# Cross attention of a decoder layer: narrower score matmuls on compact keys, routing and norms by pairs of tiles, and the shared expert started earlier

## The chip, the cores and the metric

The kernel runs on one core of a Trainium2 chip, written for its engines one by one: TensorE (PE in the profile), VectorE (DVE), ScalarE (ACT), GpSimd (POOL) and SyncE (SP, which issues transfers). The metric is the device time of one launch in microseconds (us), lower is better.

## The reference

One decoder layer over 32 sequences of 64 tokens, 2048 tokens of width 256, all in float32:

```python
x = layernorm(x + self_attention(x))        # 16 heads of 16, causal, ALiBi, tanh cap 30
x = layernorm(x + cross_attention(x, ctx))  # 32 query heads of 8, 8 key/value heads of 8, 64 context rows
x = layernorm(x + moe(x))
# cross attention, per sequence and query head h of key head k = h // 4
w = softmax(q[h] @ ctx[k].T / sqrt(8)); out[h] = w @ ctx[k]
# moe: 64 experts of 176, each token goes to 6
scores = softmax(x @ gate_w.T); topk_w, topk_ids = top_k(scores, 6); topk_w /= sum(topk_w) + 1e-20
routed = sum over the 6 of topk_w * down(silu(gate(x)) * up(x)); shared = down_s(silu(gate_s(x)) * up_s(x))
```

In cross attention the queries are the rows of x themselves, and keys and values are both the context rows, so there is no projection.

## The kernel before

The 2048 tokens are 16 tiles of 128 rows (two sequences each). The program has five stages in a row: query, key and value projections and self attention; cross attention; the rest of the shared expert with the tables of blocks; the routed experts, 132 blocks of 128 rows whose weights stream through a ring of eight slots (`wring`); and the sum with the last norm. There is no scheduler: each engine's order is written out by hand, and semaphores join them (`wait_ge` waits, `then_inc` signals).

In cross attention the loop `tiles(engine, cross_step, ...)` runs over the tiles. For a tile each engine has these steps. TensorE: `scores(i, r, c)` for the two chunks c of 128 columns, `turn` (eight transposes of the probabilities), `values` (16 small products with the context), the transposes of x before and after, the router's logits, and two products with `sel` that count how many earlier tokens chose an expert. VectorE: `softmax_in` (maximum L1128, subtraction L1130, once for each chunk), the context's division, sum and statistics (L1191 to L1217), and routing of the tile before (L1182 to L1221) and of the one before that (L1148 to L1170). ScalarE: `cross_exp` and `cross_evict` (PSUM to SBUF). GpSimd: `norm` (Newton steps for the reciprocal root), and six indirect transfers a tile that put the rows where their experts read them (L510). Engines take their instructions strictly in order, so a wait holds all that stands behind it.

The keys of a tile lie in `xkeys[r]`, a buffer of 128 rows by 16 heads by 128 tokens for each chunk that is zero except for each head's eight rows. So one product over 128 rows gives eight heads at once, 512 columns wide: `mm(ps[t, 2*c+q, :], x1T[:, r, c, t], xkeys[r][:, c, 8*q:8*(q+1), t])`, four a chunk. SP loads 16 pieces of keys for each tile.

After the 16th tile come `shared_up` (L849), `shared_down` (L920), `shared_product` on VectorE (L1297), and on VectorE the tables: `table_counts`, `table_prefix`, `table_ends`, and two `table_column`. GpSimd then sends eight pad runs (L529) that fill each expert's last block. ScalarE fetches the first blocks' rows only when scatters and pad runs have landed.

## Time and profile before

| | us |
|---|---|
| median of 3 runs | 829.66 (827.72 to 833.67) |
| the profiled execution, its own time | 829.64 |
| its span, first to last instruction | 827.9 |
| TensorE busy | 737.6 |
| VectorE busy | 530.9 |
| GpSimd busy | 390.9 |
| ScalarE busy | 268.9 |

The own time of the profiled execution is 1.7 us over its span and the same as the median, so a change of the span can be read as a change of the time. Busy time is summed over the whole program, whose stages have different limits, so it names no bound by itself. TensorE's granted clock was 0.925 of full speed as a mean.

### The profile page before, as it was taken

Reading aid. Unit: us, or ns where it says so; the run is one execution under the profiler, and the core shown is the slowest. Engines: PE = TensorE matmul, PEld = TensorE weight load, DVE = VectorE, ACT = ScalarE, POOL = GpSimd, SP = SyncE. Lnnn points to the kernel's source line nnn. Section 1 sums busy time; section 2 is a strip of 40 time slices with the busy share of each in tenths; the row PEclk is TensorE's granted clock in tenths of the full one; section 3 lists DMA queues with packets and bytes.
Section 4 is the critical chain, followed back from the end, with each engine's and each line's share of the span. In section 5 each row is a group of like instructions: output and inputs, shape, how many; then the busy total and the mean of one; then the engine's idle time right before and its main releaser. Section 6 shows DMA issues by size and latency. Waiting matters only on the chain.

```text
span 827.9 us, 20257 instructions
## 1 busy us (share of the span) xinstructions
PE 737.6 (89%) x5065; PEld 482.3 (58%) x5066; DVE 530.9 (64%) x1742; ACT 268.9 (32%) x559; POOL 390.9 (47%) x473
## 2 busy tenths in 40 slices
PE   6979988888889887779889999999999999998683
PEld 3557745455656565345466666666666666665431
DVE  7357776878787887473256666666666666665346
ACT  2446756343444443201112222222222222222103
POOL 3411342265656566670025555555555555554300
PEclk9999999886787677699999999999999999999897
DMA  8970001021212126357048888898898989987393
GB/s 268 295 244 21 4 6 35 17 97 68 101 68 94 66 93 221 129 197 309 8 101 193 197 195 188 182 203 188 181 201 197 195 197 197 192 184 156 59 391 115
DMA packets 86366, 125.29 MB, mean 151 GB/s; under 512 B 12225, under 2 KB 63921, under 8 KB 85170
## 3 DMA queue, kind: packets, MB, share of 16 engines
q0 software_dynamic: 25536, 41.96, 24.8%
q1 hardware_dynamic: 39314, 62.01, 24.2%
q10 hardware_dynamic: 21472, 20.77, 8.8%
q8 instruction: 23, 0.38, 0.2%
q14 instruction: 21, 0.17, 0.1%
HBM read 71.59 MB, written 50.74 MB: 148 GB/s over the span
## 4 chain that ended last, share of the span: by engine, by line
PE 37%; DMA 31%; DVE 11%; SPq 9%; issue 7%; ACT 4%; POOL 0%; DVEq 0%; ACTq 0%; POOLq 0%
DMA big<-in_wdn 29%; PE ps L816 7%; SPq L404 5%; PE ps L849 4%; PE ps L837 4%; PE ps L734 4%; PE ps L825 3%; SPq L383 3%; PE ps L920 2%; PE ps L774 2%; PE ps L790 2%; ACT prob L608 2%; PE ps L744 1%; PE ps L961 1%; PE ps L759 1%
## 5 line engine op out<-in xcount | busy, mean ns | idle before, releaser
L541 POOL DMA_INDIRECT acc_d<-reg_q,toks x132 | 204.8, 1551 | 209.1 <-DVE reg_q L1368 132.9
L961 PE MATMUL ps<-big,reg_q 128*128 x528 | 179.5, 463 | 1.1 <-DVE reg_q L1336 1.1
L980 PE MATMUL ps<-big,reg_q 88*128 x528 | 137.1, 381 | 0.6 <-ACT reg_q L685 0.6
L980 PEld LDWEIGHTS ps<-big,reg_q 88*128 88x128 f32 x528 | 98.7, 190 | 38.6 <-issue 11.0
L510 POOL DMA_INDIRECT rows_d<-x_sb,slot x96 | 94.9, 988 | 30.5 <-issue 28.7
L961 PEld LDWEIGHTS ps<-big,reg_q 128*128 128x128 f32 x528 | 90.6, 192 | 29.6 <-issue 1.8
L1336 DVE COPY reg_q<-ps 128x256 f32<-128x256 f32 x132 | 56.0, 424 | 70.2 <-PE ps L951 46.2
L685 ACT ACTIVATE reg_q<-ps 88x256 f32<-88x256 f32 x132 | 50.0, 379 | 156.3 <-PE ps L971 111.9
L1368 DVE TENSOR_SCALAR reg_q<-ps,wcol 128x256 f32<-128x256 f32 x132 | 63.8, 483 | 29.5 <-PE ps L980 28.6
L689 ACT ACTIVATE reg_q<-ps 128x176 f32<-128x176 f32 x132 | 41.8, 317 | 124.1 <-PE ps L961 124.1
L1355 DVE TENSOR_TENSOR reg_q<-reg_q,ps 128x176 f32<-128x176 f32 x132 | 44.3, 336 | 38.5 <-ACT reg_q L689 38.2
L971 PE MATMUL ps<-ident,reg_q 128*88 128x128 f32 x264 | 55.5, 292 | 13.6 <-DVE reg_q L1355 6.3
L837 PEld LDWEIGHTS ps<-cbuf,prob 128*64 128x64 f32 x1024 | 45.7, 178 | 24.7 <-ACT prob L608 12.3
L971 PEld LDWEIGHTS ps<-ident,reg_q 128*88 128x88 f32 x264 | 21.8, 123 | 59.6 <-DVE reg_q L1355 53.0
L837 PE MATMUL ps<-cbuf,prob 128*64 128x18 f32 x1024 | 46.3, 239 | 8.5 <-ACT prob L608 8.5
L951 PE MATMUL ps<-ident,reg_q 128*128 128x128 f32 x264 | 50.5, 274 | 0.6 <-DVE xT_sb L1301 0.6
L849 PE MATMUL ps<-reg_v,wsgu_sb 128*128 128x512 f32 (+1 forms) x96 | 45.6, 627 | 2.6 <-DVE reg_v L1297 1.2
L1128 DVE TENSOR_REDUCE xmax<-ps 128x16 f32<-128x1024 f32 x32 | 39.1, 1221 | 11.6 <-PE ps L816 10.2
L602 ACT ACTIVATE reg_v<-reg_v 128x1024 f32<-128x1024 f32 x32 | 33.7, 1052 | 28.2 <-DVE reg_v L1130 28.2
L816 PE MATMUL ps<-xT_sb,x1T 128*64 128x512 f32 x128 | 42.0, 790 | 0.4 <-DVE reg_v L1130 0.4
L825 PE MATMUL ps<-ident,reg_v 128*128 128x128 f32 x256 | 42.0, 319 | 0.0
L608 ACT ACTIVATE prob<-ps 128x1024 f32<-128x1024 f32 x32 | 32.7, 1023 | 25.5 <-PE ps L825 25.5
(214 smaller groups left out, 1075.4 us busy)
## 6 DMA issues: line engine op xcount, KB each, us to landing
big<-in_wgu SPq DMA_DIRECT2D x64, 352.0 KB
reg_q<-rows_d ACTq DMA_DIRECT2D x134, 136.0 KB
big<-in_wdn SPq DMA_DIRECT2D x64, 176.0 KB
acc_d<-pad SPq DMA_DIRECT2D x68, 128.0 KB, 2.2
reg_v<-acc_d SPq DMA_DIRECT2D x8, 512.0 KB, 8.3
big<-acc_d SPq DMA_DIRECT2D x8, 512.0 KB, 7.8
cbuf<-xval POOLq DMA_DIRECT2D x16, 144.0 KB, 2.1
acc_d<-reg_q,toks POOLq DMA_INDIRECT x132, 4.6
```

The costliest lines, as they stand in the source:

```text
L510: g.indirect_dma_start(out=rows_d[:, :], out_offset=bass.IndirectOffsetOnAxis(ap=slot[:, 8 * j + k:8 * j + k + 1], axis=0), in_=x_sb[:, j, ...
L541: g.indirect_dma_start(out=acc_d[:, :], out_offset=bass.IndirectOffsetOnAxis(ap=toks[:, q:q + 1], axis=0), in_=y_sb[:, q, :], in_offset=No ...
L816: last = mm(ps[t, 2 * c + q, :], x1T[:, r, c, t], xkeys[r][:, c, 8 * q:8 * (q + 1), t], start=True, stop=True)
L825: last = pe.transpose(ps[:, 4 + n // 4, (n % 4) * P:(n % 4 + 1) * P], xprob[:, r, c, n * P:(n + 1) * P], ident[:])
L837: last = mm(ps[b * S:(b + 1) * S, 6, (8 * c + n) * 18:(8 * c + n + 1) * 18], xpT[:, c, n * P + b * S:n * P + (b + 1) * S], xvr[:, r, b, k, :],
L849: last = mm(ps[0:m, SBANK[f] + u, :], wsgu_sb[:, k, u * SF + f0:u * SF + f0 + m], x2T[:, k, bass.ds(n * N512, N512)], start=(k == 0), stop ...
L951: last = pe.transpose(ps[:, r, c * P:(c + 1) * P], xg[:, q, c * P:(c + 1) * P], ident[:])
L961: last = mm(ps[:, 2 + r, 0:2 * F], xgT[:, r, c * P:(c + 1) * P], wring[:, bass.ds(w_slot * W_SLOT + c * 2 * F, 2 * F)], start=(c == 0), st ...
L971: last = pe.transpose(ps[0:FH, 4 + r, c * P:(c + 1) * P], act[:, r, c * FH:(c + 1) * FH], ident[:])
L980: last = mm(ps[:, 6 + r, 0:D], actT[0:FH, r, c * P:(c + 1) * P], wring[0:FH, bass.ds(slots[0] * W_SLOT + WGU + c * D, D)], start=(c == 0), ...
L1336: v.tensor_copy(xgT[:, r, :], ps[:, r, 0:D]).then_inc(b_xgT, 1)
L1368: v.tensor_scalar(y_sb[:, q, :], ps[:, 6 + r, 0:D], wcol[:, q:q + 1], None, ALU.mult).then_inc(b_y, 1)
```

## The change

1. **Scores.** The heads are laid out by groups of 32 rows. `scores(i)` issues 16 products a tile, each over 32 rows, 64 output rows and 256 columns, whose zero-filled keys now take four heads in place of eight. The four row groups write four PSUM banks, the two sequences two halves of the output rows. Keys of eight tiles lie in SBUF at once (`xkeys[half]`), loaded by 32 transfers a half; the second half lies in `reg_qk`, which GpSimd zeroes when self attention's scores are done. The run-time loop is gone: all 16 tiles are written out.
2. **Order in a tile.** All of a tile's scores are one step. VectorE does both chunks' softmax in a row, then the context of the tile before, then routing.
3. **Pairs.** Router logits, choice of experts (`choose`), ranks, places (`place`), the norm (`norm`, now `newton_group` on two tiles) and the transposes of x2 run once for two tiles. `choose` works on the exponentials without dividing by their sum; the 0/1 marks are added up by three halvings in place of one reduction. The rows of x2 are scaled on ScalarE in place (`x2_rows`), where before VectorE scaled them and ScalarE copied.
4. **Copies left out.** `xvr` (a GpSimd transfer a tile), `x1r`, `x2r`, `x2Tr` and the logits' copy are gone: the operands are read where they lie.
5. **Shared expert.** Its twelve `shared_up` units use two pairs of banks in turn, those of the scores, and the first ones stand between the last tiles' steps.
6. **Weights.** The first four experts' weights load from tile 8 on, the other four after tile 16's scores. The pad run's source moves to the projection weights' buffer.

```diff
+        XK = XG * HT
+        xkeys = [[a.rearrange("p (q t) -> p q t", q=XG) for a in homes]
+                 for homes in ((wring[:, 0:XK], xT_sb[:, :, :].rearrange("p c t -> p (c t)")),
+                               (reg_qk[:, 0:XK], reg_qk[:, XK:2 * XK]))]
...
-        pad_run = reg_qk[:, 2 * KC * T - PR * ROW:]
+        pad_run = w_all[:, :]
...
+            def keys(half):
+                for g in range(RG):
+                    for q in range(XG):
+                        at = slice(g * 32 + q * XD, g * 32 + (q + 1) * XD)
+                        for c in range(KC):
+                            sp.dma_start(xkeys[half][c][at, q, :], key_rows[g, :, c, half * HT:(half + 1) * HT]).then_inc(xk_in[half], 16)
...
+            sp.wait_ge(xs_mm, NT // 2)
+            for e in range(WS // 2):
+                weights(e, e)
+            sp.wait_ge(xs_mm, NT)
+            for e in range(WS // 2, WS):
                 weights(e, e)
...
+            pool.wait_ge(sc_mm, NT)
+            g.memset(reg_qk[:, :], 0.0).then_inc(xz[2], 1)
...
+            def norm(n):
+                of = slice(n * GT, (n + 1) * GT)
+                pool.wait_ge(xn_stat, (n + 1) * GT)
+                newton_group(g, Steps(pool, xn_steps, n, GROUP_STEPS), cmv[:, of, :], crs[:, of], cnm[:, of], stmp[:, :, 0:GT], False)
+                pool.sem_inc(xn_rs, 1)
...
+            norm(0)
+            norm(1)
+            for n in range(2, NG):
+                scatter((n - 2) * GT)
+                norm(n)
+                scatter((n - 2) * GT + 1)
+            for j in range((NG - 2) * GT, NT):
+                scatter(j)
...
+            def x2_rows(n):
+                sc.wait_ge(xn_rs, n + 1)
+                for j in range(n * GT, (n + 1) * GT):
+                    a.activation(x_sb[:, j, 0:D], x_sb[:, j, 0:D], ACT.Identity, bias=cnm[:, j:j + 1],
+                                 scale=crs[:, j:j + 1]).then_inc(x2_done, 1)
...
+            for i in range(NT + 1):
+                if i >= 1:
+                    cross_evict(i - 1, 0)
+                    cross_evict(i - 1, 1)
+                if i == 1:
+                    for j in range(NT - GROUP, NT):
+                        scale_row(j)
+                if i + 1 < NT:
+                    cross_rows(i + 1)
+                if i % 2 and i >= 3:
+                    x2_rows(i // 2 - 1)
+                if i < NT:
+                    cross_exp(i, 0)
+                if i % 2 and i >= 3:
+                    x2_columns(i // 2 - 1)
+                if i < NT:
+                    cross_exp(i, 1)
+                if i % 2 and i >= 3:
+                    logit_exp(i // 2 - 1)
...
+            def scores(i):
+                pe.wait_ge(x1_ev, i + 1)
...
+                wait(pe, xs_sub, 2 * i)
+                for c in range(KC):
+                    for g in range(RG):
+                        rows = slice(g * 32, (g + 1) * 32)
+                        for b in range(2):
+                            t = slice(b * S, (b + 1) * S)
+                            at = i % (NT // 2) * P + b * S
+                            last = mm(ps[t, g, c * XG * S:(c + 1) * XG * S], x1T[rows, i % 2, c, t],
+                                      xkeys[i // (NT // 2)][c][rows, :, at:at + S], start=True, stop=True)
+                last.then_inc(xs_mm, 1)
...
+            for i in range(NT):
+                if i >= 1:
+                    turn(i - 1, 0)
+                    scores(i)
+                    turn(i - 1, 1)
+                    if i >= 6 and i % 2 == 0:
+                        pe.wait_ge(rk_free, (i - 4) // 2)
+                    values(i - 1, 0)
+                if i + 1 < NT:
+                    if i >= 4 and i % 2 == 0:
+                        pe.wait_ge(lg_exp, (i - 2) // 2 * GT)
+                    cross_rows(i + 1)
+                if i >= 1:
+                    if i >= 5 and i % 2:
+                        ranks((i - 5) // 2)
+                    values(i - 1, 1)
+                if i >= 3 and i % 2:
+                    n = (i - 3) // 2
+                    pe.wait_ge(xp_ev, i * 2)
+                    x2_columns(n)
+                    pe.wait_ge(x1_ev, min(i + 2, NT))
+                    logits(n)
+            pe.wait_ge(xs_sub, 2 * NT)
+            turn(NT - 1, 0)
+            shared_up(0)
+            turn(NT - 1, 1)
+            pe.wait_ge(rk_free, NG - 2)
+            values(NT - 1, 0)
+            values(NT - 1, 1)
+            shared_up(1)
             pe.wait_ge(xc_free, NT)
...
+            ranks(NG - 2)
+            shared_up(2)
+            pe.wait_ge(xp_ev, 2 * NT)
+            x2_columns(NG - 1)
+            pe.wait_ge(lg_exp, (NG - 1) * GT)
+            logits(NG - 1)
+            shared_up(3)
+            shared_down(0)
+            pe.wait_ge(rk_free, NG - 1)
+            ranks(NG - 1)
+            shared_up(4)
+            shared_up(5)
+            shared_up(6)
...
+            shared_up(7)
+            shared_up(8)
+            shared_up(9)
             pe.wait_ge(tb_row, 2)
...
+            shared_down(2)
+            shared_up(10)
+            shared_up(11)
+            shared_down(3)
...
+                marked = rt.start(v.tensor_tensor(hot, ei[:].unsqueeze(1).unsqueeze(1).to_broadcast([P, GT, TOPK, NE]),
+                                                  choice.unsqueeze(3).to_broadcast([P, GT, TOPK, NE]), ALU.is_equal))
...
+                third = TOPK // 2
+                halved = rt.start(v.tensor_tensor(halfhot, hot[:, :, 0:third, :], hot[:, :, third:, :], ALU.add))
...
+                rt.then(v.tensor_tensor(sel[:], halfhot[:, :, 0, :], halfhot[:, :, 1, :], ALU.add))
+                v.tensor_tensor(sel[:], sel[:], halfhot[:, :, 2, :], ALU.add).then_inc(sel_in, 1)
...
+            for i in range(NT):
+                cross_softmax(i)
+                if i >= 1:
+                    cross_context(i - 1)
+                if i >= 5 and i % 2:
+                    place((i - 5) // 2)
+                if i >= 4 and i % 2 == 0:
+                    choose((i - 4) // 2)
+                if i >= 3 and i % 2:
+                    logit_max((i - 3) // 2)
+            cross_context(NT - 1)
+            choose(NG - 2)
+            shared_product(0)
+            shared_product(1)
+            place(NG - 2)
+            logit_max(NG - 1)
+            shared_product(2)
+            choose(NG - 1)
+            shared_product(3)
+            shared_rows(0)
+            place(NG - 1)
             t = Steps(ve, c_dve, 0, 200)
                 t.then(v.tensor_scalar(cols[:, 2 + c:3 + c], cols[:, 2 + c:3 + c], float(PAD_ROW), None, ALU.add))
...
             table_counts()
-            shared_product(0, 0)
+            shared_product(4)
             end = pre[table_prefix()]
-            shared_product(0, 1)
+            shared_product(5)
             table_ends(end)
-            shared_product(0, 2)
             table_column(end, 0)
-            shared_step(0)
+            shared_product(6)
             table_column(end, 1)
-            shared_step(1)
+            shared_rows(1)
+            ve.sem_inc(tb_cols, 1)
+            shared_product(7)
+            shared_product(8)
             table_out()
-            shared_step(2)
-            shared_step(3, more=False)
+            shared_product(9)
+            shared_rows(2)
+            shared_product(10)
+            shared_product(11)
+            shared_rows(3)
```

TensorE, one tile in the middle of cross attention. `big,x1T` are scores, `ident,reg_v` the turn, `cbuf,prob` values, `gw_sb` logits, `sel` the counts. Before:

```order
L816 MATMUL ps<-big,x1T 64x512 x4
L866 MATMUL ps<-ident,x1r 128x128 x2
L825 MATMUL ps<-ident,reg_v 128x128 x8
L876 MATMUL ps<-sel,tri 128x64
L877 MATMUL ps<-sel,ones 128x64
L816 MATMUL ps<-big,x1T 64x512 x4
L837 MATMUL ps<-cbuf,prob 64x18 x16
L893 MATMUL ps<-ident,vbuf 128x128 x2
L825 MATMUL ps<-ident,reg_v 128x128 x8
L901 MATMUL ps<-gw_sb,vbuf 128x64 x2
L837 MATMUL ps<-cbuf,prob 64x18 x16
```

After, an odd tile; `xval,prob` are values and `ident,x_sb` transposes of x:

```order
L805 MATMUL ps<-ident,reg_v 128x128 x8
L791 MATMUL ps<-big,x1T 64x256 x16
L805 MATMUL ps<-ident,reg_v 128x128 x8
L820 MATMUL ps<-xval,prob 64x18 x16
L774 MATMUL ps<-ident,x_sb 128x128 x2
L851 MATMUL ps<-sel,tri 128x64
L848 MATMUL ps<-sel,ones 128x64
L851 MATMUL ps<-sel,tri 128x64
L848 MATMUL ps<-sel,ones 128x64 x2
L820 MATMUL ps<-xval,prob 64x18 x16
L831 MATMUL ps<-ident,x_sb 128x128 x4
L840 MATMUL ps<-gw_sb,reg_v 128x64 x4
```

The two score steps of four 512-column products became one step of 16 products with 256 columns; the four rows with `sel`, the four transposes of x2 and the four logit products stand in odd tiles alone.

VectorE, the same stage, from one tile's softmax on. Before:

```order
L1128 TENSOR_REDUCE xmax<-ps 128x16
L1130 TENSOR_TENSOR reg_v<-ps,xmax 128x1024
L1141 TENSOR_SCALAR vbuf<-res,lmv,lrs 128x256
L1148 TENSOR_TENSOR pos<-ps,off 128x64
L1149 TENSOR_TENSOR off<-off,ps 128x64
L1128 TENSOR_REDUCE xmax<-ps 128x16
L1130 TENSOR_TENSOR reg_v<-ps,xmax 128x1024
L1155 TENSOR_TENSOR reg_q<-reg_q,pos 128x384
L1161 COPY logit<-ps 128x64
L1164 TENSOR_REDUCE slotf<-reg_q 128x6
L1167 TENSOR_REDUCE lmax<-logit 128x1
L1170 CAST slot<-slotf 128x6
```

After, an odd tile behind its softmax (context of the tile before, then `place` and the maximum of the logits):

```order
L1143 RECIPROCAL xrec<-ps 128x32
L1145 TENSOR_TENSOR reg_q<-ps,xrec 128x256
L1148 TENSOR_TENSOR x_sb<-reg_q,x_sb 128x256
L1150 BN_STATS cstats<-x_sb 128x6
L1152 BN_AGGR cmv<-cstats 128x2
L1193 TENSOR_TENSOR pos<-ps,off 128x128
L1196 TENSOR_TENSOR off<-off,ps 128x64
L1197 TENSOR_TENSOR reg_q<-reg_q,pos 128x768
L1198 TENSOR_REDUCE slotf<-reg_q 128x12
L1200 CAST slot<-slotf 128x2x6
L1156 TENSOR_REDUCE lmax<-ps 128x2
L1158 TENSOR_SCALAR lnmax<-lmax 128x2
```

Work on 384 columns for each tile became work on 768 for each second tile, and nothing of the routing stands between the two halves of a softmax any more.

TensorE, the end of cross attention. Before:

```order
L837 MATMUL ps<-cbuf,prob 64x18 x16
L876 MATMUL ps<-sel,tri 128x64
L877 MATMUL ps<-sel,ones 128x64
L849 MATMUL ps<-reg_v,wsgu_sb 128x512 x4
L893 MATMUL ps<-ident,vbuf 128x128 x2
L901 MATMUL ps<-gw_sb,vbuf 128x64 x2
L849 MATMUL ps<-reg_v,wsgu_sb 128x512 x4
L876 MATMUL ps<-sel,tri 128x64
L877 MATMUL ps<-sel,ones 128x64
L849 MATMUL ps<-reg_v,wsgu_sb 96x512 x4
L849 MATMUL ps<-reg_v,wsgu_sb 128x512 x4
L920 MATMUL ps<-wsd_sb,reg_v 128x256 x12
```

After:

```order
L805 MATMUL ps<-ident,reg_v 128x128 x8
L861 MATMUL ps<-reg_v,wsgu_sb 128x512 x4
L805 MATMUL ps<-ident,reg_v 128x128 x8
L820 MATMUL ps<-xval,prob 64x18 x32
L861 MATMUL ps<-reg_v,wsgu_sb 128x512 x4
L851 MATMUL ps<-sel,tri 128x64
L848 MATMUL ps<-sel,ones 128x64
L851 MATMUL ps<-sel,tri 128x64
L848 MATMUL ps<-sel,ones 128x64 x2
L861 MATMUL ps<-reg_v,wsgu_sb 96x512 x4
L831 MATMUL ps<-ident,x_sb 128x128 x4
L840 MATMUL ps<-gw_sb,reg_v 128x64 x4
```

Three `wsgu_sb` units now stand ahead of the last pair's x2 transposes and logits, one of them ahead of the last tile's values.

## Rows read from the trace of the kernel before

**Rows 1.** Busy time by stage: stretch, length, busy of each engine, clock, DMA share, GB/s.

```profile
119.12:316.50 197.38, 172.60 (x1548) 111.78 (x1548) 159.04 (x404) 89.56 (x159) 109.49 (x209) 0.79 0.20 68
...
418.95:765.00 346.05, 337.36 (x1533) 229.12 (x1534) 217.61 (x897) 88.72 (x255) 195.48 (x126) 1.00 0.86 187
```

**Rows 2.** The chain that ended last, two tiles apart: start, us, what.

```profile
217.40 2.56 PE ps L816 x8
244.69 2.54 PE ps L816 x8
```

**Rows 3.** Busy time in two neighbouring stretches of cross attention, columns as in rows 1.

```profile
219.00:232.00 13.00, 12.63 (x98) 8.95 (x95) 10.04 (x30) 5.00 (x10) 7.81 (x12) 0.50 0.24 86
232.50:245.50 13.00, 10.60 (x116) 6.79 (x117) 11.16 (x31) 6.99 (x12) 8.58 (x15) 1.00 0.25 86
```

**Rows 4.** Timeline, TensorE at half and at full clock: start, us, engine, line, what.

```profile
222.00 1.92 PE L825 MATMUL ps<-ident,reg_v 128*128 128x128 f32 x8
223.71 0.96 PE L901 MATMUL ps<-gw_sb,vbuf 128*128 128x64 f32 x4
225.03 1.90 PE L837 MATMUL ps<-cbuf,prob 128*64 128x18 f32 x32 [0.37 <-ACT prob L608]
226.76 3.66 PE L816 MATMUL ps<-xT_sb,x1T 128*64 128x512 f32 x8
...
234.59 1.06 PE L837 MATMUL ps<-cbuf,prob 128*64 128x18 f32 x32
235.85 1.04 PE L825 MATMUL ps<-ident,reg_v 128*128 128x128 f32 x8
```

**Rows 5.** Self attention: a stretch, columns as in rows 1; then the timeline of its scores.

```profile
80.00:100.00 20.00, 20.00 (x483) 15.20 (x482) 16.11 (x33) 14.41 (x21) 9.81 (x29) 1.00 0.02 4
...
69.83 0.69 PE L759 MATMUL ps<-tilt_q,tilt_k 32*64 32x256 f32 x16
70.31 0.72 PE L765 MATMUL ps<-big,reg_q 32*64 32x128 f32 x32
```

**Rows 6.** Groups by line, 140 to 320 us: busy us, mean ns, idle before.

```profile
L1130 DVE TENSOR_TENSOR reg_v<-ps,xmax 128x1024 f32<-128x1024 f32 x27 | 33.1, 1224 | 0.9
L1128 DVE TENSOR_REDUCE xmax<-ps 128x16 f32<-128x1024 f32 x27 | 33.0, 1221 | 6.7 <-PE ps L816 5.3 <-DVE off L1149 0.7 <-DVE vbuf L1141 0.4
L602 ACT ACTIVATE reg_v<-reg_v 128x1024 f32<-128x1024 f32 x28 | 29.4, 1052 | 25.1 <-DVE reg_v L1130 25.1
L510 POOL DMA_INDIRECT rows_d<-x_sb,slot x69 | 67.9, 983 | 21.1 <-issue 21.1
L1164 DVE TENSOR_REDUCE slotf<-reg_q 128x6 f32<-128x384 f32 x13 | 7.0, 542 | 0.0
```

**Rows 7.** Timeline, first and last of a context's five VectorE steps.

```profile
133.90 0.36 DVE L1191 RECIPROCAL xrec<-ps 128x32 f32<-128x32 f32 x1 [2.75 <-PE ps L837]
...
135.90 0.18 DVE L1217 BATCH_NORM_AGGREGATE lmv<-lstats 128x2 f32<-128x6 f32 x1
```

**Rows 8.** Timeline, GpSimd: first and last of sixteen Newton steps for four tiles.

```profile
117.51 0.19 POOL L118 TENSOR_SCALAR stmp<-smv 128x4 f32<-128x4 f32 x1 [3.95 <-DVE smv L1103]
...
121.78 0.23 POOL L126 TENSOR_SCALAR snm<-snm 128x4 f32<-128x4 f32 x1
```

**Rows 9.** The chain that ended last, in the shared expert.

```profile
381.72 5.19 PE ps L920 x24
386.92 6.88 PE ps L849 x16
```

**Rows 10.** Stretches of the third stage, columns as in rows 1.

```profile
324.50:344.50 20.00, 14.08 (x92) 10.50 (x93) 8.93 (x33) 2.96 (x7) 12.65 (x25) 0.50 0.61 208
...
384.00:388.00 4.00, 4.00 (x17) 2.94 (x16) 1.27 (x3) 0.00 (x0) 0.00 (x0) 1.00 0.97 398
```

**Rows 11.** Timeline, the last pad run on GpSimd, and the experts' first work.

```profile
373.72 0.96 POOL L529 DMA_INDIRECT rows_d<-big,pad_at  x1 [0.30 <-issue]
...
418.95 0.63 PE L951 MATMUL ps<-ident,reg_q 128*128 128x128 f32 x4 [0.61 <-DVE xT_sb L1301]
```

693 lines of the change are left out of this document (272 added, 421 removed).

## The prediction

> **What bounds the kernel now.** I read the busy time by stage first [rows 1]. The change touches cross attention (119 to 316.5 us) and what lies between it and the routed experts (from 419 us). The experts' stage (346 us) keeps its code, its 132 blocks and a busy TensorE, so I carry it over unchanged. The question is when the experts start: now at 418.95 [rows 11].
>
> The chain of waits shows the period of cross attention: the same score step comes back after 244.69 - 217.40 = 27.3 us, two tiles, 13.65 each [rows 2]. Neighbouring tiles differ in one thing, TensorE's granted clock [rows 3]: 0.50 (1.2 GHz) in one, 1.00 (2.4 GHz) in the next. In the slow one TensorE is busy 12.6 of 13 us and VectorE 10.0; in the fast one 10.6 against 11.2. So there is no single bound: TensorE sets the pace at half clock, a handing to and fro with VectorE at full clock. That a fast tile is no shorter than a slow one says that the in-order waits cost as much as either engine.
>
> **TensorE's part.** Its prices at full and half clock are 1.04 and 1.92 us for a turn of eight transposes, 1.06 and 1.90 for a values step; two logit products take 0.96 at half clock, and one chunk's four score products 3.66, so 7.3 a tile [rows 4]. The new scores have no row in cross attention, but self attention has the same form: eight products over 32 rows with 256 columns start at 69.83 and the next line starts at 70.31, 0.48 us for eight [rows 5]. Sixteen are 0.96 plus some 0.2 until the last has ended: 1.15 at full clock, 2.1 at half. For two tiles (the eight single transposes of x and x2 are one more turn; counts and logits together 3.8 at half clock, 2 at full):
> half clock: 5 x 1.92 + 4 x 1.90 + 2 x 2.1 + 3.8 = 25.2; full clock: 5 x 1.04 + 4 x 1.06 + 2 x 1.15 + 2 = 13.7.
>
> The Trainium skill ("TensorE: Matmul & The Clock Gate", Part 3, the measured speedups) gives four row groups at once 3.07 times the speed of one, not 4. By that the step would be some 0.3 us dearer, an estimate that adds 5 us in 16 tiles; the row, of the same form, is what I use.
>
> **VectorE's part.** A softmax is two reductions of 1.22 and two subtractions of 1.22: 4.9 us a tile, unchanged [rows 6]. The context's five steps run from 133.90 to 136.08 when nothing stands between them [rows 7]: 2.1 now, since the interleaving that filled their gaps is gone. Routing: 384 elements cost 0.54 and 1024 cost 1.22 [rows 6], so 768 cost 0.95. `choose` has one such step, 0.55 for the halves, two adds of 128 columns near 0.3, and a dozen small ones at 0.15 to 0.25: 4.1, and 4.6 with the gaps between dependent steps. `place` has two steps of 0.95 and three small ones: 2.8. The logits' maximum and its sign: 0.5. An even tile takes 4.95 + 2.1 + 4.6 = 11.65, an odd one 4.95 + 2.1 + 2.8 + 0.5 = 10.35, two tiles 22.0.
>
> **Who waits.** At full clock I follow an odd tile from the start of its softmax. The exponential of chunk 0 ends at 2.45 + 1.05 + 0.05 = 3.55 [rows 6]. TensorE, waiting for `sel` until that start, does the counts (1.2), values (2.4), then x2's transposes, logits until near 5.8, the turn (6.9) and the next scores (8.0): ready before VectorE is free at 10.35. In an even tile the scores must wait for the softmax to end at 4.95 and are ready at 6.2, against 11.65. So at full clock VectorE bounds, 22.0 us for a pair. At half clock TensorE's 25.2 bounds; overlaps at the ends of steps take a little off, hand-overs put it back.
>
> GpSimd: twelve scatters for a pair at 0.98 + 0.31 = 1.29 [rows 6] are 15.5, and Newton's sixteen steps 4.5 [rows 8]: 20.0, hidden under 22, with 2 us to spare. The norm's result is wanted about 6.5 us after it can start, by ScalarE's `x2_rows`, behind which `cross_exp` is queued, and TensorE's turn behind that. Hidden in the steady state, bare at tile 3: there VectorE's free time is short and I count 10.7 for the tile, not 6.7.
>
> The key transfers move from 16 a tile to 64 in all, under self attention or far ahead of tile 8: nothing. The dropped copies ran on ScalarE and GpSimd, which are not the bound: nothing by themselves. The earlier weights have 100 us before they are used: nothing.
>
> **The clock.** TensorE will now stand idle for 8 of 22 us when the clock is full, half of it in one piece, at the wait for `sel`. Before, it stood idle 2.4 of 13 us ahead of a fall and was back after a slow tile in which it was busy 97% of the time [rows 3]. The Trainium skill (the same page, Part 1) says that the throttled state is the default and activity releases it; that speaks against a change that takes TensorE work away, and taken alone it gives the second case below. I take the clock to be low for 65% of cross attention, more than the half of now, because idle time grows in the fast tiles while a slow pair is still bound by TensorE. A pair is then 22.0 + 0.65 x 3.2 = 24.1, call it 24.2 with hand-overs.
>
> **Cross attention.** The first scores move ahead of the last output product, about 1 us earlier than 119.12 [rows 1]: 118. Tiles 0 to 3 without routing: a tile is softmax 4.95 and scores 1.15, or softmax and context 6.7 to 7.0: 6.2 + 7.8 (ScalarE scales the last self-attention rows here) + 6.7 + 10.7 gives 149.4 for the start of tile 4. Eleven tiles more, 5.5 x 24.2 = 133.1: the last softmax starts at 282.5, not near 314.
>
> **From there to the experts.** Half of what was spent here before: an up unit costs 6.88 / 2 = 3.44 and a down step 5.19 [rows 9]; twelve and four are 62.1. The last tiles' turns, values, transposes and counts are 11 more. TensorE waits three times: about 5 for the last context and `choose`, 4 before the first rows of `shared_down` (VectorE is in the second `choose`), and 8 while both table columns stand ahead of `shared_rows(1)`. Together 90 after the last softmax's start at full clock. With the first ten microseconds of TensorE work at half clock, as 324.5 to 344.5 shows it now [rows 10], it is 98.5. I take 95. A second chain runs beside it: GpSimd has six tiles' scatters (46 us), a norm and eight pad runs (10) left, hence ends near 70, and the pad runs' transfers kept the DMA engines at 0.97 until 388, 13 us after the last issue at 374.7 [rows 10, 11]. With 4 us for the experts' first rows that is 88: hidden, by a few us.
>
> Sum: 282.5 + 95 = 377.5 against 418.95, 41.4 us less. The profiled execution took 829.64, with a median of 829.66, so the forecast is **788 us**.
>
> **Rivals.**
> The clock stays low all through cross attention. For it: the idle pieces above. Against it: TensorE becomes busy without a break at half clock, which brought the clock back each time before. A pair is 25.6, the stage ends at 149.4 + 5.5 x 25.6 = 290.2, plus 98.5: 388.7, hence 799 us.
> The clock is mostly high. Self attention, with the same small scores, had a clock of 1.00 [rows 5]; but TensorE was busy without a break there. Then 149.4 + 5.5 x 22.2 = 271.5, plus 90: 361.5, hence 772 us.
> A wait takes the old one's place: `x2_rows` waits for the norm behind six scatters, and holds `cross_exp`, in every odd tile as in tile 3. Its price is tile 3's excess, 3 to 4 us a pair, since part of it is VectorE's slack: 5.5 x 3 = 16.5, hence 805 us.
> Slower: the row groups don't run side by side. Then the scores cost what they cost before, 7.3 at half clock [rows 4]; a pair at half clock costs 25.2 + 2 x 5.2 = 35.6, and with the clock low throughout the experts start at 149.4 + 196 + 98.5 = 444, hence 854 us. It decides from a pair of 31 us on. Self attention's rows speak against it [rows 5].
> That it doesn't do what it says: the stage is held by VectorE's and ScalarE's waits that are not in my sum, and only the tail gains. With 27.3 kept for a pair the experts start at 149.4 + 150 + 95 = 394.5: 805 us, still faster, because tiles 0 to 3 no longer pay for routing in their shadow.
>
> **How the numbers follow.** Forecast 45%, clock low 20%, clock high 15%, held by the norm or by unlisted waits 14%, slower 4%, and 2% for an end within 1%. The range 768 to 808 takes in all but the last two and the outer edges of the others. Within 1% is about what a measurement here can tell from no change, 821 to 838. Faster by more than 1%: 93%.
>
> **What the new profile would show.** Two tiles apart in the chain: 24 us (22 at full clock, 25 to 26 at half). Scores near 1.15 us at a clock of 1.00. VectorE busy over 85% of cross attention. The third softmax starts about 14 us after the first. TensorE's longest waits on `sel`. The experts' first transposes near 377, and 346 us from there to 765's counterpart. The prediction fails if `cross_exp` is found late behind `x2_rows`, if the scores take over 2 us at full clock, or if the pad runs land after the last `shared_down`.

## The result and the profile after

The changed kernel took 780.44 us (median of four runs, 776.08 to 787.46), beside 830.82 for the kernel before: a ratio of 0.940, 95% interval 0.936 to 0.945. The forecast was 788, with 768 to 808 as its range. The profiled execution took 783.63 us, its span 781.9. Four of the executions traced below (norm on VectorE, two passes, idle products, four edits) were slow ones, over 1.5% above the fastest of their kernel.

The stages after, in the columns of [rows 1]: cross attention up to the last tile's softmax, from there to the experts' first work, the experts' blocks to their last product.

```profile
118.28:271.47 153.19, 121.19 (x1796) 97.21 (x1798) 128.40 (x258) 80.71 (x121) 93.72 (x174) 0.80 0.23 73
271.47:366.45 94.98, 79.90 (x368) 49.48 (x366) 49.37 (x154) 19.90 (x34) 57.51 (x79) 0.93 0.48 181
366.45:738.65 372.20, 355.58 (x1584) 240.73 (x1584) 224.00 (x923) 92.11 (x264) 201.92 (x131) 0.98 0.82 177
```

[Rows 1] was cut at other places: its first stretch ends inside the last tile's softmax and its third, at 765.00, before the last blocks. The places that match 271.47 and 738.65 (the last product's end) are in the kernel before:

```profile
312.60 1.21 DVE L1128 TENSOR_REDUCE xmax<-ps 128x16 f32<-128x1024 f32 x1
784.46 1.13 PE L980 MATMUL ps<-big,reg_q 88*128 x4 [0.56 <-ACT reg_q L685]
```

So the last softmax starts 41.1 us earlier, the stretch behind it shrank from 106.4 to 95.0, and the experts' blocks take 372.2 instead of 366.6. The experts start at 366.45 instead of 418.95 [rows 11], 52.5 us earlier, but the span is only 46.0 shorter: from their start to the end it is 415.45 us now and was 408.95. So three numbers want a reason: the last softmax at 271.47 (forecast 282.5), the 95.0 us behind it (forecast 95), and the 6.5 us that the experts lost.

**A pair of tiles.** Two neighbouring stretches, each from the start of one softmax to the next, an even tile (context, `choose`) and then an odd one (context, `place`, the logits' maximum):

```profile
195.18:204.91 9.73, 8.13 (x156) 6.60 (x156) 9.49 (x24) 5.76 (x8) 7.59 (x11) 1.00 0.28 103
204.91:217.36 12.45, 9.16 (x95) 7.25 (x96) 9.28 (x18) 5.49 (x11) 9.05 (x19) 0.62 0.16 57
```

Against [rows 3] both engines have lost work. In the even tile VectorE is busy for 9.5 of 9.7 us. In the odd one it does as much (9.3) and still 12.45 us pass, with TensorE's granted clock at 0.62 instead of 1.00. VectorE's waits and TensorE's between tile 4 and the last softmax (engine, what waited, for whom: us in all, times, longest):

```profile
DVE xmax L1135 <- PE ps L791: 14.5, 6, 3.2
...
PE ps L831 <- ACT x_sb L583: 9.2, 5, 2.4
PE ps L805 <- ACT prob L577: 4.6, 7, 0.9
PE ps L840 <- ACT reg_v L589: 3.9, 5, 0.8
```

VectorE waits once in two tiles, for the scores (L791). TensorE stands in front of the transposes of x2 (L831), for the rows of x2 that ScalarE scales (L583). What ScalarE waited for is on the timeline, start, us, engine, line, in order of time over the four engines:

```profile
201.73 0.18 DVE L1152 BATCH_NORM_AGGREGATE cmv<-cstats 128x2 f32<-128x6 f32 x1
...
202.37 0.96 POOL L468 DMA_INDIRECT rows_d<-x_sb,slot  x1 [0.31 <-issue]
203.40 0.40 POOL L109 TENSOR_SCALAR stmp<-cmv 128x2 f32<-128x2 f32 x1
...
208.25 0.23 POOL L117 TENSOR_SCALAR cnm<-cnm 128x2 f32<-128x2 f32 x1
...
208.56 1.09 ACT L583 ACTIVATE x_sb<-x_sb,cnm,crs 128x256 f32<-128x256 f32 x2 [3.47 <-POOLq L461]
...
209.56 1.04 ACT L572 ACTIVATE reg_v<-reg_v 128x1024 f32<-128x1024 f32 x1
209.79 1.09 PE L831 MATMUL ps<-ident,x_sb 128*128 128x128 f32 x4 [2.37 <-ACT x_sb L583]
211.66 1.94 PE L840 MATMUL ps<-gw_sb,reg_v 128*128 128x64 f32 x8 [0.78 <-ACT reg_v L589]
213.40 1.91 PE L805 MATMUL ps<-ident,reg_v 128*128 128x128 f32 x8
215.24 2.01 PE L791 MATMUL ps<-big,x1T 32*64 32x256 f32 x32
...
217.36 1.23 DVE L1135 TENSOR_REDUCE xmax<-ps 128x16 f32<-128x1024 f32 x1 [2.82 <-PE ps L791]
```

Read it as a loop. The statistics of a pair are ready at 201.9, 6.7 us after the even tile's softmax began at 195.18. GpSimd is still issuing a tile's scatters and takes the norm up at 203.40 (1.5 later), is done at 208.5 (5.1), ScalarE scales the rows of both tiles and TensorE begins on them at 209.8 (1.3); it transposes, does the logits, the first turn and the scores until 217.3 (7.5), and the next even softmax starts at 217.36. The parts add up to the 22.18 us between the two softmaxes. This pair is one of the long ones: the five from tile 4 on take 21.1, 20.8, 22.2, 22.0 and 22.2 us. `choose`, the odd tile's softmax and `place` lie beside the loop, not in it. Its TensorE pieces ran at 1.2 GHz: transposes 1.09, logits 1.94, the turn 1.91, the scores 2.01. In an odd tile of the run with idle products, below, they ran at 2.4 GHz in 0.63, 1.08, 1.04 and 1.12. By my estimate from these rows the loop at full clock would be 22.2 - 3.1 = 19.1 us, no longer than VectorE's own work for a pair (19.4). So the loop sets the pair together with the low clock in the odd tile, not by itself.

**The chain that ended last** now passes through GpSimd and its transfers, not TensorE:

```profile
336.97 0.96 POOL rows_d L468
338.23 0.95 POOL rows_d L486
...
347.02 16.11 DMA rows_d<-w_all,pad_at
...
364.21 2.19 DMA reg_q<-rows_d
366.45 0.45 PE ps L958 x2
```

From its first scatter (172.55) to its last pad run (347.02), 175 us, GpSimd has no gap over 1.2 us. But TensorE's last `shared_down` ended at 365.5, so a second chain is within 1 us of this one, and the chain of waits shows just one of the two. TensorE's largest wait in the tail is one of those forecast:

```profile
321.74 2.76 PE L871 MATMUL ps<-wsd_sb,reg_v 128*128 128x256 f32 x12
330.73 1.65 PE L871 MATMUL ps<-wsd_sb,reg_v 128*128 128x256 f32 x3 [6.23 <-DVE xT_sb L1215]
```

### The profile page after: what moved, and what is told of

It is laid out like the page before. It is cut to its first block, busy times and chain, and to the rows that moved or that the text cites. A ratio compares the mean times of both kernels' runs of the same rounds, so it can differ in the third digit from the quotient of the medians.

```text
span 781.9 us, 19535 instructions
## 1 busy us (share of the span) xinstructions
PE 687.8 (88%) x5337; PEld 470.1 (60%) x5338; DVE 501.2 (64%) x1582; ACT 263.0 (34%) x521; POOL 387.8 (50%) x458
## 4 chain that ended last, share of the span: by engine, by line
DMA 35%; SPq 9%; issue 5%; PE 4%; DVE 2%; POOL 1%; ACT 0%; ACTq 0%; DVEq 0%; POOLq 0%
DMA big<-in_wdn 31%; SPq L369 5%; SPq L345 3%; DMA rows_d<-w_all,pad_at 2%; PE ps L968 2%; PE ps L1024 1%; POOL rows_d L486 1%; DMA reg_v<-acc_d 1%; PE ps L987 1%; DMA acc_d<-reg_q,toks 1%; DVE fstats L1385 1%; SPq L346 1%; POOL rows_d L468 0%; PE ps L978 0%; PE ps L958 0%
## 5 line engine op out<-in xcount | busy, mean ns | idle before, releaser
L498 POOL DMA_INDIRECT acc_d<-reg_q,toks x132 | 204.4, 1548 | 189.2 <-DVE reg_q L1361 141.6
L968 PE MATMUL ps<-big,reg_q 128*128 x528 | 181.7, 467 | 1.2 <-DVE reg_q L1329 1.2
L468 POOL DMA_INDIRECT rows_d<-x_sb,slot x96 | 98.0, 1021 | 39.6 <-issue 27.1
L805 PEld LDWEIGHTS ps<-ident,reg_v 128*128 128x128 f32 x256 | 36.3, 173 | 23.3 <-issue 14.2
L861 PE MATMUL ps<-reg_v,wsgu_sb 128*128 128x512 f32 (+1 forms) x96 | 43.3, 603 | 0.0
L1137 DVE TENSOR_TENSOR reg_v<-ps,xmax 128x1024 f32<-128x1024 f32 x32 | 39.2, 1225 | 1.1
L820 PE MATMUL ps<-xval,prob 128*64 128x18 f32 x1024 | 36.4, 214 | 0.1
```

What stands on the lines that cost most here:

```text
L468: g.indirect_dma_start(out=rows_d[:, :], out_offset=bass.IndirectOffsetOnAxis(ap=slot[:, 8 * j + k:8 * j + k + 1], axis=0), in_=x_sb[:, j, ...
L498: g.indirect_dma_start(out=acc_d[:, :], out_offset=bass.IndirectOffsetOnAxis(ap=toks[:, q:q + 1], axis=0), in_=y_sb[:, q, :], in_offset=No ...
L805: last = pe.transpose(ps[:, 4 + n // 4, (n % 4) * P:(n % 4 + 1) * P], xprob[:, i % 2, c, n * P:(n + 1) * P], ident[:])
L861: last = mm(ps[0:m, SBANK[u % 2] + k2, :], wsgu_sb[:, k, k2 * SF + f0:k2 * SF + f0 + m], x2T[:, k, n * N512:(n + 1) * N512], start=(k == 0 ...
L968: last = mm(ps[:, 2 + r, 0:2 * F], xgT[:, r, c * P:(c + 1) * P], wring[:, bass.ds(w_slot * W_SLOT + c * 2 * F, 2 * F)], start=(c == 0), st ...
```

## The experiments

Two theories went in. **A**: GpSimd sets it, in the pair through the norm in the loop, in the tail through its queue. **B**, that of my sum: VectorE or TensorE set the pair and the tail, GpSimd is hidden. All edits are to the changed kernel, each timed in turns with the kernel before on the same chip.

**Four small steps more in the norm, on GpSimd.**

```diff
+    for _ in range(4):
+        steps.then(g.tensor_tensor(t, rstd, rstd, ALU.mult), alone)
     for grown in (1, 2, 16):
```

> The changed kernel with four idle Newton steps more in each of the eight norms of the cross attention, on GpSimd (some 0.27 us each, 1.1 us a norm). Theory A: in the changed kernel GpSimd sets the end of routing, since from its first scatter (172.55) to its last pad run (347.98) it shows no wait over 1.2 us, and the norm of a pair lies in the loop that sets the pair. By A six of the eight norms lie behind the first scatter, 6 x 1.1, and two before it in the loop: 6.5 to 9 us longer than the changed kernel's 780.4, so about 788. Theory B, that of my forecast: VectorE or TensorE set the pair and the tail, GpSimd is hidden: within 1 us of 780.4.

Measured: ratio 0.949 (0.943 to 0.955), against 0.940 some 7 us more, as A says. The pair grew from 21.65 to 22.64 us. Five traces whose cross attention has the changed kernel's code have pairs of 21.62 to 21.72, so 1.0 us is clear of what they differ by. TensorE's wait for ScalarE's rows, 9.2 us in five odd tiles of the changed kernel and 10.1 in its copy, is 14.6 here: 0.9 to 1.1 more in each, about the whole length of the four steps.

**One 768-column step more in `choose`, on VectorE.**

```diff
+                again = rt.start(v.tensor_tensor(hot, ..., ALU.is_equal))
+                rt.done(again)
```

> The changed kernel with the 768-column comparison of choose done twice, 0.96 us of VectorE eight times. Theory A (the loop through GpSimd's norm): choose stands behind the statistics and falls into VectorE's wait of 2.8 us for the scores of each even tile, so six of the eight cost nothing and the two of the tail at most 1 us each: 780 to 782. Theory B (VectorE sets the pair): 8 x 0.96 = 7.7 us more, 788.

Measured: ratio 0.948 (0.944 to 0.951), against 0.940 some 6 us more; pair 22.12, 0.47 more, half of what VectorE was given. Neither theory's number, and in the total nearer to B's: the even tile, which holds `choose` and no wait, grew from 9.7 by the full step, and the odd tile's wait gave half of it back. The five pairs changed by 0.5, 1.3, 0.2, 0.6 and -0.2 us, so the 0.47 is a mean of unlike ones. The tail grew by 3 us, which neither theory had.

**The score products twice.**

```diff
-                        for b in range(2):
+                        for b in (0, 1, 0, 1):
```

> The changed kernel with the 32 products of scores issued a second time with the same result (64 instead of 32 for each tile, 1.1 us more at full clock and 2.0 at half). Theory A: the scores of the even tiles lie in the loop (statistics, norm, second rows, their transposes, logits, first turn, scores, softmax), those of the odd ones don't: 6 to 7 pairs x 1.1 to 2.0 = 7 to 14 us more, 788 to 794. If VectorE alone sets the pair: 0 to 3 us. If TensorE were what all tiles wait for: 16 x 1.1 to 2.0 = 18 to 32 us more, 798 or above.

Measured: ratio 0.951 (0.946 to 0.956), against 0.940 some 9 us more, inside A's range; pair 22.36, 0.7 more for two doubled steps. The doubled step took 3.64 us at the lower clock and 2.33 to 2.70 at the higher, against 2.01 and 1.12. TensorE's mean clock was 0.86 in cross attention instead of 0.80, which gave part of the cost back. Whether it rose because TensorE was busier isn't shown: the run with idle products, below, has nearly the same busy share and 0.81.

**The norm worked out on VectorE.** Nine steps, two Newton passes, all scatters in a row on GpSimd.

```diff
                 v.bn_aggr(cmv[:, i, :], cstats[:, i % 2, :]).then_inc(xn_stat, 1)
+                if i % 2:
+                    ve.wait_ge(xn_stat, i + 1)
+                    two_passes(v, Steps(ve, xn_steps, n, 9), cmv[:, of, :], crs[:, of], cnm[:, of], xntmp)
+                    ve.sem_inc(xn_rs, 1)
...
-            norm(0)
-            norm(1)
-            for n in range(2, NG):
-                scatter((n - 2) * GT)
-                norm(n)
-                scatter((n - 2) * GT + 1)
```

> The changed kernel with the root of the cross attention's norm worked out on VectorE instead of GpSimd: two Newton passes instead of three, in nine steps of about 0.16 us, 1.5 us a pair; all scatters then follow each other on GpSimd. Theory A: GpSimd loses some 40 of its 175 us, and the loop's 6.6 us of norm and wait become 1.5; the pair falls to VectorE's 18.8 + 1.5 = 20.3 us at best, D15 comes about 8 us earlier, and with the tail then set by TensorE the experts start 8 to 10 us earlier: about 772. Theory B (VectorE sets the pair, GpSimd is hidden): 8 x 1.5 = 12 us more, 792.

Measured: ratio 0.954 (0.947 to 0.961), slower than the changed kernel by over 1%. A's forecast of 772 fell. Two neighbouring softmaxes, start, us, with no wait between them but this:

```profile
211.44 1.22 DVE L1134 TENSOR_REDUCE xmax<-ps 128x16 f32<-128x1024 f32 x1
...
221.17 1.23 DVE L1134 TENSOR_REDUCE xmax<-ps 128x16 f32<-128x1024 f32 x1
...
226.42 0.36 DVE L1142 RECIPROCAL xrec<-ps 128x32 f32<-128x32 f32 x1 [0.37 <-PE ps L819]
...
233.51 1.22 DVE L1134 TENSOR_REDUCE xmax<-ps 128x16 f32<-128x1024 f32 x1
```

These are an odd tile of 9.7 and an even one of 12.3; VectorE's own 19.4 a pair and the nine steps, 1.9 in all, make 21.3. The loop no longer passed through GpSimd, and VectorE stood at once in its place, with waits for the values steps and some for the scores on top (mean 22.8). And the tail was 98.0 us, 3 longer, with GpSimd rid of its norms, which spoke against A in the tail as well.

The next four ran on one chip, the first of them the unchanged copy.

**The changed kernel again.**

> The changed kernel itself, once more, so that the three beside it are measured against it on the same chip. Both theories: the ratio of 0.9404 again within its interval (0.936 to 0.945), and the same starts of the softmaxes.

Measured: 782.78 us, ratio 0.935 (0.927 to 0.943), pair 21.72, tail 94.6. So ratios of the same code differ by some 0.5% between chips or turns; I compare with 0.935 in what follows, and lean on the traces. Against 0.935 the four runs above would each have cost some 5 us more than said there, so their costs in the total are no sharper than that.

**The shared expert begun late.** The moved calls, TensorE's shown:

```diff
             turn(NT - 1, 0)
-            shared_up(0)
             turn(NT - 1, 1)
...
             ranks(NG - 1)
+            shared_up(0)
+            shared_up(1)
+            shared_up(2)
+            shared_up(3)
+            shared_down(0)
```

> The changed kernel with the early part of the shared expert (four products up, one down, with their activations, products and rows) put behind the ranks of the last pair on every engine. The four up (3.9 us each at full clock) and the down (5.4) are 21 us that no longer fill TensorE's waits of the last routing. Theory A (GpSimd's scatters and pads set the start of the experts, TensorE ends at the same time by chance): the last slots come some 15 us earlier, which GpSimd, with scatters queued up to 338, can't use, and TensorE ends 10 to 15 us later, so 10 to 15 us longer than the changed kernel. Rival C (the early start gained nothing, the tail is bounded elsewhere): within 2 us of it.

Measured: 807.25 us, ratio 0.963 (0.955 to 0.972). The last softmax starts as before (154 us after the first), and the tail is 115.2 instead of 94.6: 20.6 us, all of the 21 us of work that no longer fills waits. GpSimd's last pad run stayed where it was, at 348.48, and the experts started 40 us behind it. So in this run the tail is TensorE's alone.

**Pad runs early.**

```diff
             for j in range((NG - 2) * GT, NT):
                 scatter(j)
+                if j == NT - 1 - 2:
+                    (the eight pad runs and their two waits)
```

> The changed kernel with the eight pad runs issued ahead of the last twelve scatters on GpSimd, at about 323 instead of 338. Pad runs took 16.1 us to land and a scatter 2 to 13. Theory A1: the first rows come 3 to 8 us earlier, the experts' first transposes start at 365.6 at best since TensorE's shared expert ends at 365.5, but the rows then flow as in the kernel before, its first blocks run at full clock and the first slot of the weights is free 10 us after the start instead of 15: 5 us less than the changed kernel. Theory A2 (both chains end together, and the low clock at the start of the experts has another cause): 0 to 1 us less.

Measured: ratio 0.939 (0.929 to 0.948), the same as without. The last pad run is issued at 333.61 instead of 349.98, and the tail is 94.6 us, to the tenth that of the copy. The chain that ended last was the wrong one to work on: TensorE's, which ties with it, holds the start alone. A1's second half fell for the most part, since the experts' first 10 us had a clock of 0.66 here and in the copy, and the first refill came after 12.6 us, not 10 (13.6 in the copy).

**Two Newton passes instead of three, still on GpSimd.**

```diff
-    for grown in (1, 2, 16):
+    for grown in (1, 2):
```

> The changed kernel with two Newton passes instead of three in the norm of the cross attention on GpSimd (the root is then good to some 5e-6 of its value): four steps of 0.27 us fewer in each of eight norms. Theory A (the loop through the norm sets the pair, GpSimd's queue the end of routing): the mirror image of the run with four steps more, whose pair was 1.0 us longer: pair 20.6 instead of 21.65, the last softmax 5 to 7 us earlier, and with it GpSimd's and TensorE's ends: 5 to 7 us less. Theory B (VectorE at its limit): 0 to 2 us less, since VectorE alone needs 19.7 us a pair.

Measured: 773.94 us, ratio 0.923 (0.915 to 0.932) against 0.935. The time fell as A says, but its profiled execution, the longest of this kernel's four at 782.55, has a pair of 21.66. The two stretches of a pair there:

```profile
193.80:206.90 13.10, 11.23 (x144) 9.33 (x146) 9.57 (x25) 6.49 (x11) 8.78 (x14) 0.61 0.25 90
206.90:216.40 9.50, 8.13 (x112) 6.80 (x110) 9.16 (x17) 4.44 (x7) 6.68 (x12) 0.82 0.17 64
```

The wait for the scores is gone from this pair, and another has come: the context (L1157) waits up to 3.3 us for the values (L834), since TensorE, at 1.2 GHz there, does the turns and the values steps at 1.9 each. Mean clock 0.73. The kernel with three edits, below, has the same code in cross attention and shows it otherwise:

```profile
193.50:203.20 9.70, 8.02 (x156) 6.61 (x156) 9.46 (x25) 6.35 (x8) 7.61 (x11) 1.00 0.29 103
203.20:214.00 10.80, 8.88 (x96) 7.07 (x94) 9.29 (x18) 5.13 (x11) 7.82 (x14) 0.68 0.16 60
```

Pair 20.3, mean clock 0.85. TensorE's wait for the rows is 4.2 us in five odd tiles, 1.0 to 1.2 less in each than in the changed kernel and its copy, for a norm that is 1.1 shorter. The same instructions in this stage give 20.3 or 21.7 us, with the clock at 1.00 in the even tile here and at 0.61 there; what decides which of them comes isn't shown.

**Idle products in TensorE's wait.** Six in each pair, to hold the clock.

```diff
                     pe.wait_ge(xp_ev, i * 2)
+                    for _ in range(6):
+                        mm(ps[:, 5, 0:P], ident[:], ident[:], start=True, stop=True)
                     x2_columns(n)
```

> The changed kernel with six idle products (128 by 128, of the identity) in each pair where TensorE waits for the second rows, ahead of their transposes: the work fills a wait of 1.4 to 2.8 us and nothing else is changed. Theory D (TensorE's clock is what the pair still hangs on: it was at half in part of each pair, and transposes, logits, first turn and scores of an even tile, which all lie in the loop, took 1.1, 1.9, 1.9 and 2.0 us there against 0.6, 1.0, 1.06 and 1.1 at full): the granted clock of the cross attention rises from 0.80 to 0.9 or more, and the pair falls from 21.65 by up to 2 us: 5 to 12 us less than the changed kernel. Rival (the clock doesn't follow such filling, or the pair hangs on the norm's latency alone): the clock stays at 0.8, and the idle products stand in the way where the wait is shorter than they are: 0 to 5 us more.

Measured: ratio 0.932 (0.927 to 0.937), no difference from 0.935 that the intervals allow. The mean clock stayed at 0.81 and the pair at 21.4, though TensorE was now busy for 102.4 of 118.2 us (87%). The mean hides something. Two neighbouring tiles, an even one and an odd one:

```profile
196.06:207.37 11.31, 9.70 (x127) 7.58 (x128) 9.66 (x24) 5.83 (x11) 8.86 (x12) 0.70 0.29 105
207.37:216.89 9.52, 8.46 (x140) 7.42 (x138) 9.18 (x17) 4.84 (x7) 6.73 (x17) 1.00 0.09 35
```

Here the odd tile ran at 1.00, took 9.5 us and had no wait for the scores, with the norm at its full length. The low clock stood in the even tile, where the context waited up to 3.0 us for the values. So the mean didn't rise, and the experiment doesn't tell what a higher one would give; the low clock only stood in another tile, and VectorE's wait with it. The run with two passes had the same rhythm without idle products, so it isn't shown that they brought it about.

**The second group's rows ahead of the table's columns**, with the pad runs early.

```diff
+            shared_product(6)
+            shared_rows(1)
             table_column(end, 0)
-            shared_product(6)
             table_column(end, 1)
-            shared_rows(1)
```

> The changed kernel with the pad runs early (as before: no gain by itself) and, on VectorE, the shared expert's rows of the second group put ahead of both columns of the table (TensorE's transposes of the table two products later). In the changed kernel TensorE waits 6.2 us there. Theory E (the tail is TensorE's own chain, with GpSimd's pads landing just under it): the experts start 4 to 6 us earlier, 89 to 91 us after the last softmax begins instead of 94.6, and the kernel takes 4 to 6 us less. Theory A (GpSimd bounds it, by its scatters instead of its pads): 0 to 1 us less.

Measured: 774.09 us, ratio 0.920 (0.913 to 0.927). The tail is 87.1 instead of 94.6, 7.5 us. What stands in TensorE's row where the wait of 6.23 us was:

```profile
324.22 5.36 PE L869 MATMUL ps<-wsd_sb,reg_v 128*128 128x256 f32 x24
329.41 7.03 PE L859 MATMUL ps<-reg_v,wsgu_sb 128*128 128x512 f32 x16
336.99 0.27 PE L938 MATMUL ps<-ident,cols 128*8 128x128 f32 x1 [0.54 <-DVEq L1310]
```

Theory E holds, with the early pads as its condition: the experts start 87.1 us after the last softmax, and the pad runs of the changed kernel had landed only 91.7 after it (363.1). The rows ahead without the early pads were not run.

**Three edits together** (two passes, pads early, rows first), and **a fourth** (the norm ahead of both tiles' scatters).

> The changed kernel with three edits: two Newton passes in the cross norm, pad runs early, rows of the second group ahead of the table. If the edits add up: the 9 us of the shorter norm and 4 to 6 of the rows, 13 to 15 us less than the changed kernel, a ratio to before of 0.918 to 0.922. If the shorter norm's gain came by chance of the clock (its profiled execution had the clock at 0.73 in the cross attention and no gain in the pair): 5 to 8 us less.

> The kernel with the three edits (two Newton passes, pad runs early, rows of the second group first) and one more: GpSimd works out the norm of a pair ahead of both tiles' scatters instead of between them. With the three edits the pair was 20.3 us and VectorE still waited 1.2 us a pair for the scores of the even tile. If the loop through the norm still sets the pair: VectorE's own limit of 19.7 us is reached, 0.4 to 0.6 us a pair, 2 to 4 us less than with the three edits, a ratio to before of 0.913 to 0.916. If the scatters that are pushed back are what counts (GpSimd needs 12 x 1.27 us of scatters and 4.2 of norm a pair, 20.3 with its pauses): 0 to 2 us more.

Measured: 769.05 us, ratio 0.918 (0.912 to 0.924) with three, 0.920 (0.915 to 0.926) with four. The edits add up to less than the sum of their ratios. In the profiled execution of the three, the fastest of its six (760.13), they show in full: last softmax 145.6 us after the first instead of 153.6, tail 85.4, experts at 350.3. The fourth edit leaves the pair at 20.32 in both, so its first theory fell. It pushes the scatters back, and in its trace the tail is 87.9, since the experts now wait for their rows and no longer for TensorE:

```profile
351.14 0.44 PE L970 MATMUL ps<-ident,reg_q 128*128 128x128 f32 x2 [3.09 <-DMA reg_q<-rows_d]
```

That is what the second theory named (0 to 2 us more), and the total can't tell it from no change. The three edits are the best version here, 8.2% under the kernel before; compared on the same chip they are 1.8% under the changed kernel. No run takes the new scores, the pairs or the left-out copies away one at a time, so how the 41 us of cross attention divide among them isn't shown.

The stages of all profiled executions, in us (pair: tiles 4 to 14 divided by 5; tail: last softmax to the experts; last column: experts' start to the end):

```
                     tiles 0-3   pair  clock   tail  experts'   first    to the
                                                     first 10   refill   end
                                                     us: clock  after
changed kernel         35.0     21.65   0.80   95.0    0.60      14.9    415.4
its copy               35.1     21.72   0.81   94.6    0.66      13.6    419.4
steps more, GpSimd     38.3     22.64   0.80   97.7    0.66      12.7    417.7
step more, VectorE     35.2     22.12   0.80   98.1    0.66      12.6    417.6
scores twice           39.8     22.36   0.86   93.9    0.56      14.6    423.0
shared expert late     35.3     21.72   0.80  115.2    0.66      12.6    420.6
norm on VectorE        34.4     22.82   0.76   98.0    1.00       9.8    423.9
pads early             36.2     21.62   0.81   94.6    0.66      12.6    417.3
two passes             33.4     21.66   0.73   92.1    1.00       9.9    415.2
idle products          35.1     21.36   0.81   95.4    0.66      12.6    423.0
rows first             35.1     21.72   0.81   87.1    1.00       9.9    411.3
three edits            34.3     20.32   0.85   85.4    1.00       9.8    408.1
four edits             34.1     20.32   0.85   87.9    0.53      14.3    420.7
```

## Why the prediction was right, and where not

The direction, the size and the range held, in part by luck. VectorE's own work was 2.6 us a pair less than forecast; on top of it the sum put 2.2 for the clock, where the runs show 2.3 for a loop that the sum did not have. And the errors of the stages cancel to 4.5 us. Step by step, against the forecast's 788.2 for the profiled execution, which took 783.6.

**The scores** hold: forecast 1.15 us at full clock and 2.1 at half, measured 1.12 and 2.01. The row groups do run side by side: a tile's scores cost 7.3 at half clock before, for the same 4096 columns that now take 2.01. The Trainium skill ("TensorE: Matmul & The Clock Gate", Part 3) has four row groups gain 3.07 times, by which I had estimated some 0.3 us more for the step; no such surcharge shows in 1.12.

**VectorE's pair** was sized too large. Forecast 22.0, measured 19.4 without the waits (9.7 for an even tile, and 9.7 for an odd one: 12.45 less the wait of 2.82). `choose` takes 3.1 us (201.83 to 204.91) and not 4.6, the context 1.9 and not 2.1: small dependent steps follow each other closely.

**The clock** is the term that was mis-sized most. I took it low for 65% of cross attention; a mean of 0.80 between the two levels 0.5 and 1.0 is low for (1 - 0.80) / 0.5 = 40%, hardly another share than before (0.79, 42%). TensorE's busy share fell from 87% [rows 1] to 79%, and the clock did not follow. The Trainium skill's rule (the same page, Part 1) that activity is what releases the clock gave the direction of my guess; in this kernel it decided nothing at this change of activity. Doubled scores (TensorE busy 105.83 of 121.6 us, 87%) came with 0.86, but idle products (also 87%) with 0.81 and two passes (86%) with 0.73. The "second case" that the prediction names beside that rule is its rival of a low clock, 799 us; it didn't come.

**Who waits** failed as a step. I followed the engines at one clock at a time and found VectorE the bound at full, TensorE at half. The measured pair has neither as its bound: VectorE is idle 12% of it. In the long pairs the loop of statistics, norm, rows, transposes, logits, turn and scores sets it, 22.2 us of latency over four engines with TensorE at 1.2 GHz. It was in my rivals ("`x2_rows` waits for the norm behind six scatters"), priced at 3 us over a pair of 24.2, where it measured 2.3 over VectorE's 19.4. Its sign is there, the first of those by which the prediction was to fail: `cross_exp` starts at 209.56, though VectorE had its operand ready at 207.39, since ScalarE's `x2_rows` stands ahead of it. TensorE's longest waits are for those rows (L583, 9.2 us), not on `sel` (2.1). The runs bear the loop out: 1.1 us more in the norm made TensorE's wait about 1 us and the pair 1.0 longer. They don't make it the only bound: 0.96 more on VectorE cost 0.47, and two doubled scores 0.7. Beside the 22.0 and 25.2 that I had summed for the engines this came out lower, a pair of 21.65 instead of 24.2, and from the start of tile 4 to the last softmax 118.2 us instead of 133.1.

**Tiles 0 to 3** took 35.0 instead of 31.4: tile 3 took 13.1 instead of 10.7, the same loop, bare for the first time, and tile 0 took 7.6 instead of 6.2.

**From there to the experts**, 95.0 against 95. The sum of TensorE's work and waits came out right, out of parts that did not: it was busy for 79.9 us instead of 73, at a mean clock of 0.93, and waited 15 instead of 17 and 5 for the clock (1.6 on `sel` of a forecast 5; 6.2 before the rows of 8, and moving the rows gave it back). GpSimd's chain "hidden, by a few us" wasn't hidden here: TensorE waited 0.9 us for its first rows, 0.7 in the copy and 1.3 with the scores twice. In the other runs it was, but for the four edits. Its last issue came 75.6 us after the last softmax and not near 70 (the parts listed for it, 46, 4.5 and 10, add up to only 61), and the pad runs' transfers took 16.1 us and not 13.

**The experts' stage**, "carried over unchanged", was 6.5 us longer. Its code and its steady state are the same. Its first 10 us have a granted clock of 0.60 against 1.00 before:

```profile
366.45:376.45 10.00, 7.34 (x18) 4.23 (x19) 2.91 (x14) 0.99 (x3) 0.00 (x0) 0.60 0.23 69
```

At 1.00 the same stretch shows 38 matrix products instead of 18, and the first slot of the weights' ring is refilled 9.8 to 9.9 us after the start in all five executions at 1.00; at 0.53 to 0.66 it is 12.6 to 14.9 us in all others. The stage's end follows its weights' transfers (31% of the chain that ended last), so a late first refill can be handed on, and here it was: GpSimd issues one transfer for each block (L498), the first 12.8 us after the experts' start instead of 8.0 in the kernel before. Counted from the experts' start, the 61st is 5.2 us later than there, the 101st 5.3, the last 5.6. That the refill is not all of it shows in the table: the norm on VectorE had its first refill after 9.8 us and took 423.9, the longest stage, and the table's stages with an early refill run from 408.1 to 423.9. There the blocks fall behind after the 80th (the 81st 1.0 us later than in the kernel before, the 111th 10.4), and why is open.

Sum of the errors of the profiled execution: +0.3 for the start, +3.6 for tiles 0 to 3, -14.9 for tiles 4 to 15, 0 for the tail, +6.5 for the experts: -4.5, and 788.2 - 4.5 = 783.7.

What stays open is why the clock is low at the experts' start in one kernel and not in the next. In the four executions in which TensorE had to wait for the first rows (the changed kernel, its copy, scores twice, four edits) it was low and the refill latest, 13.6 to 14.9 us, but it was also low in five others. With the shared expert late TensorE was busy for 10.00 and 7.92 us of the two stretches of 10 us ahead. So it was in the kernel before, and yet the next stretch has 0.66 in the one and 1.00 in the other. The late one:

```profile
368.30:378.30 10.00, 10.00 (x36) 6.52 (x35) 2.55 (x6) 1.19 (x2) 0.00 (x0) 1.00 0.05 14
378.30:388.30 10.00, 7.92 (x31) 5.16 (x29) 2.82 (x6) 0.59 (x1) 0.00 (x0) 1.00 0.21 56
388.30:398.30 10.00, 8.18 (x25) 5.25 (x26) 3.67 (x16) 1.29 (x4) 0.00 (x0) 0.66 0.12 31
```

The kernel before:

```profile
398.95:408.95 10.00, 10.00 (x36) 6.52 (x35) 2.46 (x6) 1.19 (x2) 0.00 (x0) 1.00 0.03 8
408.95:418.95 10.00, 7.92 (x30) 5.16 (x29) 2.90 (x6) 0.59 (x1) 0.00 (x0) 1.00 0.22 57
418.95:428.95 10.00, 8.17 (x38) 5.47 (x39) 5.46 (x23) 2.09 (x6) 1.61 (x1) 1.00 0.16 44
```

Nothing in the first two rows of each, ahead of the change, tells them apart.

## What to carry to other kernels

Before you add up engines, close the loops: follow one result through every engine until it meets itself one period later. Here the latency of that ring, 22.2 us at the low clock, was over each engine's work. A microsecond added outside it, on VectorE, cost half a microsecond, and one added to the norm inside it a whole one; no run took work away outside it.

When two chains tie at a barrier, the chain of waits shows one of them, and it may be the one that can't be gained from. Look for the engine whose last work ends within a microsecond of the barrier, and shorten both: the pad runs alone gave nothing, and together with the rows the tail fell by 7.5 us.

Work moved into an engine's waits is worth its full length while that engine is the bound behind them: here 21 us of the shared expert put into routing's gaps saved 20.6.
